# Softmax reciprocals spread through DRAM instead of by TensorE transposes, with the context scaled by GpSimd

### Which function is being tuned?

```python
q = _dequant_matmul(h, qw_q, scales_q)   # 32 heads of 128; k, v: 8 heads
scores = einsum('bhqd,bhkd->bhqk', rope(q), rope(k)) / sqrt(HD)
scores = where(causal, scores, min)
attn = softmax(scores)
ctx = einsum('bhqk,bhkd->bhqd', attn, v)
x = x + ga * _dequant_matmul(ctx, qw_o, scales_o)
```

### Which lines change?

VectorE turns the reciprocals in 32 by 32 blocks (`recip_turn`), a DMA stores them to a DRAM scratch row, and a second DMA loads this row to all 128 partitions of `r_spread`. ScalarE copies CTX to SBUF as it is (`ctx_copy`), and GpSimd multiplies it in place, one unit later. `times_v` has its second side in one part. At tiles whose output block goes to PROJ, the query quarter is issued ahead of the turned probabilities instead of behind them. The last unit keeps the transposes. GpSimd's low part of the context comes ahead of its query parts at t = 2.

```diff
@@ pv_parts
-            return {first: [(0, 0, 2 * half - 2)], 2: [(1, 0, half), (1, half, 2 * half)]}.get(t, [])
+            return {first: [(0, 0, 2 * half - 2)], 2: [(1, 0, 2 * half)]}.get(t, [])
@@ sync
+                if t == 1 and unit:
+                    sp.wait_ge(blocks_turned, unit)
+                    sp.dma_start(r_scratch[(unit - 1) % 2].rearrange("(t a q) -> a t q", t=TPB, q=32),
+                                 recip_blocks[0:P:32, :, :]).then_inc(r_stored, 16)
                 if t == 1 and unit + 2 < NU:
                     q_swap(unit + 2)
+                if t == 2 and unit:
+                    sp.wait_ge(r_stored, 16 * unit)
+                    if unit >= 3:
+                        sp.wait_ge(ctx_scaled, unit - 2)
+                    sp.dma_start(r_spread[:, (unit - 1) % 2, :], r_scratch[(unit - 1) % 2].partition_broadcast(P))\
+                        .then_inc(r_loaded[(unit - 1) % 2], 16)
@@ gpsimd
+            def ctx_scale(unit):
+                pool.wait_ge(ctx_copied, unit + 1)
+                pool.wait_ge(r_loaded[unit % 2], 16 * (unit // 2 + 1))
+                pool.tensor_tensor(ctx_full[:, unit % 2, :], ctx_full[:, unit % 2, :], r_spread[:, unit % 2, :],
+                                   ALU.mult).then_inc(ctx_scaled, 1)
...
+                if t == 0 and unit >= 2:
+                    ctx_scale(unit - 2)
...
+            ctx_scale(NU - 2)
             ctx_lo_part(NU - 2)
@@ scalar
+            def ctx_copy(unit):
+                act.wait_ge(side_done, 2 * (unit + 1))
+                if unit >= 2:
+                    act.wait_ge(ctx_lo_done, unit - 1)
+                act.copy(ctx_full[:, unit % 2, :], CTX).then_inc(ctx_copied, 1)
...
-                if t == 3 and unit:
-                    r_copy(unit - 1)
                 exponential(n)
...
+                if t == 3 and unit:
+                    ctx_copy(unit - 1)
@@ vector
+            def recip_turn(unit):
+                if unit:
+                    dve.wait_ge(r_stored, 16 * unit)
+                dve.wait_ge(recip_ready, unit + 1)
+                dve.transpose(recip_blocks[:, :, :].rearrange("p t q -> p (t q)"),
+                              row_recip[:, unit % 2, :].unsqueeze(2).to_broadcast([P, TPB, 32])).then_inc(blocks_turned, 1)
...
+                if summed and not late_out:
+                    q_sum(w, kt, PROJ)
                 if (u, t) in ((1, 0), (1, 2)):
                     v_lo_part(g, t // 2)
-                if summed and not late_out:
-                    q_sum(w, kt, PROJ)
...
                     recip(unit - 1)
-                if t == 3 and unit:
-                    ctx_scale(unit - 1)
+                    recip_turn(unit - 1)
@@ tensor: times_v, q_quarter_part, the loop
-                    pe.wait_ge(ctx_scaled, unit)
+                    pe.wait_ge(ctx_copied, unit)
...
-                elif t == 2 and n > TPB:
-                    pe.wait_ge(r_copied, n // TPB)
...
-                if n:
-                    turn(n - 1)
                 w = unit + AHEAD_Q
                 late_out = n in outs and out_bank(n) is PROJ
                 if w < NU and late_out:
                     q_quarter_part(n)
-                for k, (side, j0, j1) in enumerate(pv_parts(n)):
-                    if k:
-                        turn_recips(unit - 1)
+                if n:
+                    turn(n - 1)
+                for side, j0, j1 in pv_parts(n):
                     times_v(unit - 1, side, j0, j1)
                 if w < NU and not late_out:
                     q_quarter_part(n)
```

More of the change, by code:

```diff
@@ L185, in attention_phase @@
 def attention_phase(nc, hT_hi, hT_lo, acc, ident, masks, kT_parts, pT_hi, pT_lo, x, z2, gates, mod_cols, raw,
-                    columns, x_again, raw_loaded, ffn_dram, x_dram, wmod_dram, c_dram,
+                    columns, x_again, raw_loaded, r_scratch, ffn_dram, x_dram, wmod_dram, c_dram,
                     wjobs, sjobs, cos_dram, sin_dram, ident_dram, masks_dram):
@@ L218, in attention_phase @@
         row_sum, row_recip = sbuf("row_sum", [P, 2, TPB]), sbuf("row_recip", [P, 2, TPB])
+        recip_blocks = sbuf("recip_blocks", [P, TPB, 32])
         c_col, c_silu, ones = sbuf("c_col", [P, KT]), sbuf("c_silu", [P, KT]), sbuf("ones", [P, 1])
@@ L267, in attention_phase @@
         recip_ready, r_turned, r_copied = sem("recip_ready"), sem("r_turned"), sem("r_copied")
+        blocks_turned, r_stored, ctx_copied = (sem(n) for n in ("blocks_turned", "r_stored", "ctx_copied"))
+        r_loaded = [sem("r_loaded0"), sem("r_loaded1")]
         side_done, ctx_scaled, ctx_hi_done, ctx_lo_done = (
@@ L600, in _ @@
                 g, u, t, unit = place(n)
+                if t == 0 and unit >= 2:
+                    ctx_scale(unit - 2)
                 if t == 1 and unit + 1 < NU:
                     q_lo_part(unit + 1)
+                if t == 2:
+                    for w in split_slots(n):
+                        ctx_lo_part(w)
                 if t == 2 and unit + 2 < NU:
@@ L608, in _ @@
                     k_add(g + 1, u - 1)
-                for w in split_slots(n):
-                    ctx_lo_part(w)
+                if t != 2:
+                    for w in split_slots(n):
+                        ctx_lo_part(w)
                 job = job_at(n)
@@ L680, in exponential @@
                                accum_out=row_sum[:, unit % 2, t:t + 1]).then_inc(probs_ready, 1)
+            def ctx_copy(unit):
[3 more added lines that the diff above has]
+                act.copy(ctx_full[:, unit % 2, :], CTX).then_inc(ctx_copied, 1)
             def r_copy(unit):
-                act.wait_ge(r_turned, unit + 1)
-                if unit >= 2:
-                    act.wait_ge(ctx_scaled, unit - 1)
+                act.wait_ge(r_turned, 1)
+                act.wait_ge(ctx_scaled, unit - 1)
                 act.copy(r_spread[:, unit % 2, :], PROJ).then_inc(r_copied, 1)
@@ L833, in recip @@
                 dve.wait_ge(probs_ready, (unit + 1) * TPB)
-                if unit >= 2:
-                    dve.wait_ge(r_turned, unit - 1)
                 dve.reciprocal(row_recip[:, unit % 2, :], row_sum[:, unit % 2, :]).then_inc(recip_ready, 1)
+            def recip_turn(unit):
[4 more added lines that the diff above has]
+                              row_recip[:, unit % 2, :].unsqueeze(2).to_broadcast([P, TPB, 32])).then_inc(blocks_turned, 1)
             def ctx_scale(unit):
                 dve.wait_ge(side_done, 2 * (unit + 1))
-                dve.wait_ge(r_copied, unit + 1)
-                if unit >= 2:
-                    dve.wait_ge(ctx_lo_done, unit - 1)
+                dve.wait_ge(r_copied, 1)
+                dve.wait_ge(ctx_lo_done, unit - 1)
                 dve.tensor_tensor(ctx_full[:, unit % 2, :], CTX, r_spread[:, unit % 2, :], ALU.mult).then_inc(ctx_scaled, 1)
@@ L1152, in turn_recips @@
             def turn_recips(unit):
-                n, w = (unit + 1) * TPB + 2, unit + 1 + AHEAD_Q
                 pe.wait_ge(recip_ready, unit + 1)
[L1156 to L1161, removed]
+                pe.wait_ge(out_added, len(OUTS))
+                pe.wait_ge(q_sums, NU * (KT - 1))
                 for t in range(TPB):
@@ L1330, in _ @@
                         pe.wait_ge(out_added, outs_upto(n - 1))
-                        pe.wait_ge(r_copied, unit if t > 2 else unit - 1)
                     if outs[n] % TPB == 0:
@@ L1353, in _ @@
             pe.wait_ge(turn_lo, CHUNKS_UPTO[NT])
-            pe.wait_ge(r_copied, NU)
+            pe.wait_ge(r_copied, 1)
             pe.wait_ge(out_added, len(OUTS))
@@ L1615, in build @@
         attention_phase(nc, hT_hi, hT_lo, acc, ident, masks, kT_parts, pT_hi, pT_lo, x_place, z2, gates,
-                        mod_cols, raw, columns, x_again, raw_loaded, ffn, x, wmod, c, wjobs, sjobs, cos, sin, ident_dram, masks_dram)
+                        mod_cols, raw, columns, x_again, raw_loaded, r_scratch, ffn, x, wmod, c, wjobs, sjobs, cos, sin, ident_dram, masks_dram)
         ffn_phase(nc, hT_hi, hT_lo, acc, x_place, xn2, z2, columns, mod_cols, gates, ident, raw, raw_loaded, x_again, ffn,
```

### What does the profiler show before the change?

How to read it: one execution, slowest core, us unless ns; L and a number is a source line. 1 busy time by engine, 2 the same in 40 slices (tenths; PEclk the granted TensorE clock), 3 DMA queues, 4 the chain that set the end, 5 groups by cost and what they waited for, 6 DMA issues and landing times. The chain is left out here.

```text
span 1319.1 us, 19988 instructions
## 1 busy us (share of the span) xinstructions
PE 1200.0 (91%) x7100; PEld 1008.6 (76%) x7100; DVE 895.0 (68%) x1516; ACT 617.1 (47%) x1344; POOL 535.5 (41%) x411
## 2 busy tenths in 40 slices
PE   3779999999999999999999999999998789799997
PEld 2467888888888888887888788878886578678786
DVE  7878658765876587658765876587667685654444
ACT  2246554655465546545554555455554264324121
POOL 2666425542554255425542554255324242411100
PEclk9789999999999999999999999999999899999999
DMA  5222111210121112211220121112213120122222
GB/s 200 64 57 85 53 25 39 78 54 25 40 75 56 24 36 78 57 25 35 79 57 25 33 80 56 25 33 72 57 49 96 40 81 1 57 75 70 72 72 88
DMA packets 40544, 76.56 MB, mean 58 GB/s; under 512 B 5552, under 2 KB 5808, under 8 KB 40448
## 3 DMA queue, kind: packets, MB, share of 16 engines
q1 hardware_dynamic: 40448, 75.29, 20.2%
HBM read 52.20 MB, written 2.10 MB: 41 GB/s over the span
## 5 line engine op out<-in xcount | busy, mean ns | idle before, releaser
L674 ACT CAST pT_hi<-ps 128x512 fp32r<-128x512 f32 (+3 forms) x384 | 171.8, 482 | 274.7 <-PE ps L1148 269.0
L829 DVE TENSOR_REDUCE neg_max<-ps 128x1 f32<-128x256 f32 (+7 forms) x256 | 191.1, 746 | 54.2 <-PE ps L1139 53.6
L824 DVE TENSOR_TENSOR pT_lo<-ps,pT_hi 128x512 fp32r<-128x512 f32 (+3 forms) x384 | 200.2, 549 | 28.3 <-ACT pT_hi L674 28.0
L679 ACT ACTIVATE probs<-ps,neg_max 128x256 f32<-128x256 f32 (+7 forms) x256 | 192.0, 750 | 44.6 <-DVE neg_max L829 42.8
L788 DVE SCALAR_TENSOR_TENSOR q_raw<-ps,s_cols,q_raw 128x512 f32<-128x512 f32 x192 | 143.2, 746 | 88.7 <-PE ps L1115 87.9
L1190 PE MATMUL ps<-pT_hi,v_hi 128*128 128x256 f32 x640 | 196.1, 306 | 2.4 <-DVE pT_lo L824 2.2
L556 POOL TENSOR_TENSOR qT_lo<-roped,qT_hi 128x512 fp32r<-128x512 f32 x64 | 82.6, 1290 | 257.4 <-ACT qT_hi L657 257.2
L1192 PE MATMUL ps<-pT_hi,v_lo 128*128 128x256 f32 x640 | 179.8, 281 | 0.0
L1148 PE MATMUL ps<-ident,probs 128*128 128x128 f32 x1152 | 170.8, 275 | 9.8 <-DVE pT_lo L824 6.5
L1191 PE MATMUL ps<-pT_lo,v_hi 128*128 128x256 f32 x640 | 179.2, 280 | 0.0
L561 POOL TENSOR_TENSOR ctx_lo<-ctx_full,ctx_hi 128x512 fp32r<-128x512 f32 x63 | 83.3, 1324 | 182.7 <-ACT ctx_hi L693 182.7
(11 more groups left out here) (187 smaller groups left out, 2517.7 us busy)
## 6 DMA issues: line engine op xcount, KB each, us to landing
w_int<-in_wjobs SPq DMA_DIRECT2D x80, 256.0 KB, 2.8
gates<-q_raw SPq DMA_DIRECT2D x128, 128.0 KB, 2.3
raw<-in_ffn SPq DMA_DIRECT2D x28, 384.0 KB, 3.0
w_scale<-in_sjobs SPq DMA_DIRECT2D x32, 256.0 KB, 3.3
k_sined<-k_raw SPq DMA_DIRECT2D x32, 128.0 KB, 2.4
pT_hi_place<-in_x SPq DMA_DIRECT2D x3, 1024.0 KB, 9.8
out<-acc SPq DMA_DIRECT2D x8, 256.0 KB, 3.1
ctx_hi_place<-in_wmod SPq DMA_DIRECT2D x1, 1024.0 KB, 5.3
```

What stands on the lines that cost most here:

```text
L674: act.copy(turned_parts(n, j0, nj)[0], chunk_view(n, c, nj)).then_inc(turn_hi, 1)
L679: act.activation(probs_view(n), scores_view(n), ACT.Exp, bias=neg_max[:, n % 2:n % 2 + 1], scale=-1.0, accum_out=row_sum[:, unit % 2, t:t ...
L824: dve.tensor_tensor(lo, chunk_view(n, c, nj), f32(hi), ALU.subtract).then_inc(turn_lo, 1)
L829: dve.tensor_reduce(neg_max[:, n % 2:n % 2 + 1], view, AX.XY if len(view.shape) == 3 else AX.X, ALU.min).then_inc(min_ready, 1)
```

### What were the times without the change?

| | value |
|---|---|
| median of 3 runs | 1320.49 us |
| profiled execution, its time | 1320.86 us |
| its span | 1319.1 us |
| granted TensorE clock, mean | 0.982 of full speed |
| TensorE matmul busy | 1200.0 us (91%) |
| VectorE busy | 895.0 us (68%) |
| ScalarE busy | 617.1 us (47%) |
| GpSimd busy | 535.5 us (41%) |

### Did it help?

The kernel now needs 3.4% less time.

The kernel after takes 1276.62 us (median of 6 runs, 1275.79 to 1278.48), where the one before takes 1321.47 us in the same comparison. The ratio is 0.9661 with a 95% interval of 0.9647 to 0.9675: 44.8 us, or 3.4%, faster. The forecast was 1290 us with a range from 1280 us, so the direction held and the gain was 15 us larger than forecast. The profiled execution took 1276.94 us, with a span of 1275.2 us and a mean granted clock of 0.981, where the one before had 0.982: over the whole span the clock has no part in the difference.

What follows compares the result with a forecast made beforehand. The prediction took TensorE to bound the attention stretch, the other engines having idle time in every unit. Its terms, 22 + 4 + 3 + 6 - 2 - 3 = 30 us, gave 1290 us, range 1280 to 1305.

Steps and rivals of the forecast that it cites:

- VectorE's relief: Output blocks at t = 3: the context scaling leaving VectorE had held the row minimum ahead of the query sum for 0.2 us.
- the changed orders: Output blocks' wait for the query sum: issuing the query quarter ahead of the turned probabilities saves 6 us, little at t = 1.
- the costs: Given back: about 2 us at the attention's end, where scaling queues behind gate copies, and 3 us for engines met sooner.
- TensorE as the limit of the attention: Attention stretch: TensorE works nearly back to back; dropping four transposes saves about 0.35 us per unit, 22 us in 63 units.
- their wait for the query sum: TensorE's reciprocal transposes: their wait for the query sum, 4.3 us in all, goes; counted as 4 us.
- The wait for ScalarE's copy: The t = 2 query quarter on TensorE: its wait for ScalarE's copy goes, put at 3 us.
- The strongest way to end slower: Late scaled context holds up ScalarE's exponentials, 1 us in each of 64 units, giving about 1350 us; slower had chance 0.08.

### Why the gain was larger than forecast

The forecast said 1290 us, from a sum of 30 us. Measured were 1276.62 us, 44.8 us less than before. The step that failed is the price of VectorE's relief: it was counted as 0.2 us at the output tiles, and the operation put back cost 14.3 us. Two further terms were sized too low, the changed orders (6 us, measured 11.1 to 13.7) and the costs (5 us, measured 11.2).

**TensorE as the limit of the attention: held, and it is the largest single cause.** With the four reciprocal transposes per unit put back alone, their result unused, the kernel took 1298.2 us: 21.6 of the 44.8 us. The forecast counted 0.35 us per unit, the gap that they made between two matmuls, and had 22 us, and 4 us more for their wait for the query sum. That the 26 us come out near is luck, by cancellation. Where TensorE is the limit a set costs 0.43 us, as the matmul behind it also starts slower (its neighbour follows after 0.20 us instead of 0.12 us), and with its wait for the query sum 32 us in all; a third of that is given back at tiles that then wait for VectorE instead.

By the Trainium skill ("TensorE: Matmul & The Clock Gate", section "Part 4: PE-mode transpose") a 128 by 128 bf16 transpose takes about 275 ns in the context of one kernel. The trace of the kernel before agrees, for float32, on the length of one record, 273 ns. Four of them nevertheless added 0.35 us between two matmuls, since they start some 0.11 us apart, and the measured 21.6 us are a third of what 252 lengths of 273 ns would make (69 us, worked out).

**The wait for ScalarE's copy, 3 us: short.** The matmuls of the t = 2 query quarter waited for ScalarE to copy the turned reciprocals out of PSUM. Spreading the reciprocals by transposes and this copy, in place of the DMA way, cost 5.5 us beyond the transposes. The round trip through DRAM itself showed no price: 63 loads landed in 3.0 to 4.5 us each, and in the kernel after no engine's wait ended with one of them.

**The orders, 6 us: the step missed half.** With both orders put back the kernel took 11.1 us more, and given to the kernel before alone they made it 13.7 us faster (ratio 0.9892, 0.9872 to 0.9911). The reasoning on the output tiles, where the query quarter is now issued ahead of the turned probabilities, was right: in a key head (32 tiles) from the middle of the run, each of the two at t = 3 gained 0.51 us, 8 us in eight heads, and those at t = 1 nothing, the row minimum being the limit there. What the forecast left out is the other exchange in the same diff, the query sum ahead of the value low part on VectorE. In the old order the low part waited 0.86 us for ScalarE with the sum behind it, and TensorE's next quarter waited 1.20 us for the sum. The exchange gained 1.1 us at that tile and gave about 0.8 us back behind it, so 0.3 us per head are left; in the kernel before, given alone, it left 0.9 us per head.

**VectorE's relief, said to matter only 0.2 us at output tiles: this step failed.** The forecast started from VectorE's idle time in every unit and priced its lost 0.68 us operation at that one place. Put back alone, an operation of that length at the same place cost 14.3 us. An engine with idle time is still on the path where its order makes a chain: at one tile per head the multiply stood ahead of the weight that ScalarE turns into its high part before it serves the probabilities, 0.60 us each time, and a middle head took 0.9 us more in all. In the last head, where VectorE has the modulation as well, that kernel took 7.7 us more; 5.1 us of them are TensorE busy for longer on the same work at a lower granted clock (0.93 for 0.96), and 2.6 us its longer idle time. Whether the added operation brought the lower clock is not shown. Even without those 5.1 us the term is some 9 us, an estimate from these numbers, and not 0.2 us.

**What the move costs, 5 us: too low.** The forecast took 2 us at the attention's end and 3 us for engines met sooner. The end took 3.1 us more: the square root of the second norm began 1.6 us later, near the 2 us forecast, and 1.5 us came behind it, where the granted clock stood at 0.50 for 3.4 us. With the two orders, transposes, copy and VectorE's time all put back, the kernel was 11.2 us slower than before: 5.0 us at the end and 1.2 us per middle head. What was left in it is the second ScalarE copy, GpSimd's scaling and one order that neither the forecast nor a run takes singly, GpSimd's low part of the context ahead of its query parts.

In its middle heads both losses come behind a VectorE operation that began inside a GpSimd one and took twice its time (1.39 and 1.33 us for 0.68). One of them, 0.70 us per head, goes by the trace to that order: the low part waited 5.78 us for ScalarE with two ready query parts behind it, and what followed collided with VectorE. The other, 0.47 us, goes by the trace to the scaling. No kernel was run with either put back alone.

The strongest way to end slower, as the forecast had it, was a late scaled context that holds up ScalarE's exponentials by 1 us in each unit. This did not happen: in the kernel after ScalarE waited for GpSimd's scaling once, 4.61 us at the attention's end. The loss came by VectorE and GpSimd in each other's way, and the gain covered it.

**The account.** Transposes 21.6, copy 5.5, orders 11.1 and VectorE 14.3 us make 52.5 us singly; put back together they make 57.2 us, so they support each other a little or nothing, as each number is known to 2 or 3 us. The gain is these parts less the 11.2 us that the rest of the change costs. That this gives 46.0 us beside 44.8 us is no check: the kernel with all of them put back drops out of the difference, and the kernel before less the kernel after is left.

### What carries over to other kernels?

Price an operation that leaves an engine at every tile where its program order stands ahead of something that the bounding engine waits for, and not by the engine's idle share. Read every reordered pair in a diff, and look what the first of the two waits for: an operation that waits for a third engine should not stand ahead of one that is ready. The change mended this on VectorE and brought it in on GpSimd. A change that takes work from the bounding engine gives part of it back where the next engine's chain is nearly as long, so count one period tile by tile instead of multiplying one gap.

### What did the runs show of the hardware?

VectorE's dequantized weights and rotation products, 128x512 with two inputs in SBUF, took 0.68 us each or up to 1.78 us, and the longer ones all began while a GpSimd operation was running. Of the 32 dequantized weights 2 were longer before and 9 after, where GpSimd has more work and another order. The groups of VectorE after (idle, count, busy us, mean ns); before they were 50.4 us (mean 787) and 23.3 us (mean 727):

```profile
L832 DVE TENSOR_TENSOR gates<-q_raw,cosT 128x512 f32<-128x512 f32 x64 | 55.5, 867 | 0.0
...
L813 DVE SCALAR_TENSOR_TENSOR w_full<-w_int,w_scale 128x512 f32<-128x512 int32 x32 | 28.8, 901 | 0.0
```

These 10.6 us, with 63 block turnings of 0.31 us (19.6 us), are most of the reason why VectorE's busy time fell by only 9.3 us though 63 multiplies of 0.68 us (43 us) left it. The Trainium skill ("SBUF — State Buffer", section "Who interferes with whom") says that a VectorE instruction with two SBUF inputs contends with a GpSimd one that reads SBUF, and that the one that comes second waits for the first. The trace of the kernel after agrees: 17 dequantized weights beside an idle GpSimd took 0.68 us, and so did the 6 that were running when a GpSimd operation began. The 9 that began inside one took 1.15 to 1.78 us, and each ended 0.55 us behind it. No run took this contention away alone, so its share in the time was not measured.

VectorE turned 128 by 128 float32 elements in 32 by 32 blocks in 0.31 us per unit; the four transposes cost 0.43 us on TensorE, the engine that was the limit.
